# Dealing a transformer layer's units to slots in parts, with named PSUM banks

## The edit

Each unit now has a slot, and the first and last of its parts in that slot, so that a projection can be cut over two slots; units have another order and banks by name. MT and RT leave `ps_u` and join the row maxima in one stream of 18 items per group that uses the three `ps_m` banks by turns; maxima are dealt 3 + RT + ..., 5, 3 and MT + 3 to the four slots of a group. The selection's exponentials are issued tile by tile among the steps of slots 7 and 10. The SyncE queue issues MT's transfer ahead of others in a group's last slot, and keeps transfers of Q and K that end in its third slot for after that. Weights are split in the first pass (b = -2) or at the start, each as its own load lands; biases are folded later.

```diff
 UNITS = [
-    [("V3", 0)],
-    [("RT0", 0), ("OUT0", -1)],
-    [("OUT1", -1)],
-    [("MT1", 0), ("OUT2", -1), ("OUT3", -1)],
-    [("Q3", 0)],
-    [("RT1", 0), ("K3", 0), ("ZT0", 1)],
-    [("ZT1", 1), ("ZT2", 1), ("ZT3", 1)],
-    [("MT2", 0), ("Q0", 1)],
-    [("K0", 1), ("EX", 2)],
-    [("RT2", 0), ("Q1", 1)],
-    [("SEL0T", 2), ("CONV", 2)],
-    [("MT3", 0), ("K1", 1), ("XCT", 2)],
-    [("Q2", 1), ("EXT0", 2)],
-    [("RT3", 0), ("K2", 1), ("V0", 1)],
-    [("SEL1T", 2), ("V1", 1)],
-    [("MT0", 1), ("V2", 1), ("EXT1", 2)],
+    [("V3", 0, 0, 4), ("OUT0", -1, 0, 2)],
+    [("OUT0", -1, 2, 4), ("OUT1", -1, 0, 3)],
+    [("OUT1", -1, 3, 4), ("OUT2", -1, 0, 4)],
+    [("OUT3", -1, 0, 4), ("Q3", 0, 0, 1)],
+    [("Q3", 0, 1, 4), ("K3", 0, 0, 4)],
+    [("ZT0", 1, 0, 1), ("ZT1", 1, 0, 1), ("ZT2", 1, 0, 1), ("ZT3", 1, 0, 1)],
+    [("EX", 2, 0, 1), ("Q0", 1, 0, 4)],
+    [("K0", 1, 0, 4)],
+    [("CONV", 2, 0, 3)],
+    [("Q1", 1, 0, 4), ("SEL0T", 2, 0, 1)],
+    [("XCT", 2, 0, 1), ("K1", 1, 0, 4)],
+    [("Q2", 1, 0, 4), ("EXT0", 2, 0, 1)],
+    [("K2", 1, 0, 4)],
+    [("V0", 1, 0, 4), ("SEL1T", 2, 0, 1)],
+    [("V1", 1, 0, 4), ("EXT1", 2, 0, 1)],
+    [("V2", 1, 0, 4)],
 ]
-ORDER = [u for slot in UNITS for u in slot]
-BANK = {name: k % 2 for k, (name, _) in enumerate(ORDER)}
+ORDER = [(name, off) for slot in UNITS for name, off, first, _ in slot if first == 0]
+BANK = {"V3": 1, "OUT0": 0, "OUT1": 1, "OUT2": 0, "OUT3": 1, "Q3": 0, "K3": 1, "ZT0": 0, "ZT1": 1, "ZT2": 0, "ZT3": 1,
+        "EX": 0, "Q0": 1, "K0": 0, "CONV": 1, "Q1": 0, "SEL0T": 1, "XCT": 1, "K1": 0, "Q2": 1, "EXT0": 0, "K2": 1,
+        "V0": 0, "SEL1T": 1, "V1": 0, "EXT1": 1, "V2": 0}
-MAX_STEPS = [[(1, s) for s in range(4, 8)], [(1, s) for s in range(8, 12)], [(1, s) for s in range(12, 16)],
-             [(2, s) for s in range(0, 4)]]
+STREAM_SLOTS = [[("M", 1, 3), ("M", 1, 4), ("RT",), ("M", 1, 5), ("M", 1, 6), ("M", 1, 7)],
+                [("M", 1, s) for s in range(8, 13)],
+                [("M", 1, s) for s in range(13, 16)],
+                [("MT",), ("M", 2, 0), ("M", 2, 1), ("M", 2, 2)]]
...
-LN2_SLOT = [2, 4]
-NORM_SLOT = [4, 6, 9, 11]
-SIGN_SLOT = [5, 7, 10, 12]
-ROUTE_SLOT = [7, 9, 11, 14]
-PICK_SLOT = [8, 10, 13, 15]
-RELOAD_SLOT = 13
+LN2_SLOT = [3, 4]
+NORM_SLOT = [4, 6, 9, 12]
+SIGN_SLOT = [5, 7, 10, 13]
+ROUTE_SLOT = [7, 10, 11, 14]
+PICK_SLOT = [8, 11, 13, 15]
+RELOAD_SLOT = 14
+BASE_SLOT = [5, 7, 10, 13]
-GATHER_SLOT = 3
+GATHER_SLOT = 2
-SEL_NORM_SLOT = [10, 13]
-STATS_SLOT = [15, 1]
-LN1_SLOT = 2
-Z_SLOT = [3, 4]
-SEL_EXP_SLOT = [9, 12]
+SEL_NORM_SLOT = [9, 12]
+STATS_SLOT = [14, 0]
+LN1_SLOT = 1
+Z_SLOT = [2, 3]
+SEL_EXP_TILES[7] = {1: (0, 0), 3: (0, 1), 5: (0, 2), 6: (0, 3)}
+SEL_EXP_TILES[10] = {3: (1, 0), 4: (1, 1), 5: (1, 2), 6: (1, 3)}
+WEIGHT_SLOT = [8, 11, 13]
...
+def order_of_transfers():
+    slots, held = [], []
+    for t in range(SLOTS):
+        ends = [s for s in SLOT_STEPS[t] if s[0] in ("E", "MT", "RT")]
+        if t % KT == KT - 2:
+            now = [s for s in ends if s[1][0] not in "QK"]
+            held = [s for s in ends if s[1][0] in "QK"]
+        else:
+            first = [s for s in ends if s[0] == "MT"]
+            now = first + held + [s for s in ends if s[0] != "MT"]
+            held = []
+        slots.append(now)
+    return slots
...
+        def stream_bank(item):
+            return ps_m[:, STREAM.index(item) % M_BANKS, :]
...
+            def weight_parts(k):        # ScalarE, in WEIGHT_SLOT of b = -2
+                src, dst, by = ((prob, wq, SCORE_SCALE), (v, wk, 1.0), (attn_t, wv, 1.0))[k]
+                act.wait_ge(weight_in[k], 16)
+                a(dst[0][:, :, :], src[:, :, :], ACT.Copy, scale=by).then_inc(weight_hi, 1)
...
-                if kt == 0 and present(b):          # VectorE, at the slot's start
-                    recip_of_sums(b, g)
-                if kt == KT - 1 and present(mn):
-                    shift_parts(mn, mg)
+                if k == GROUP_ROWS - 1:             # VectorE, right behind the last maximum
+                    shift_parts(mn, mg)
+                if step == ("M", 2, 1) and present(next_group(b, g)[0]):
+                    recip_of_sums(*next_group(b, g))
```

More of the change, by code:

```diff
@@ L76 @@
 PARTS = {"Q": KT, "K": KT, "V": KT, "O": KT, "C": 3}
-MAX_STEPS = [[(1, s) for s in range(4, 8)], [(1, s) for s in range(8, 12)], [(1, s) for s in range(12, 16)],
-             [(2, s) for s in range(0, 4)]]
+STREAM_SLOTS = [[("M", 1, 3), ("M", 1, 4), ("RT",), ("M", 1, 5), ("M", 1, 6), ("M", 1, 7)],
+                [("M", 1, s) for s in range(8, 13)],
+                [("M", 1, s) for s in range(13, 16)],
+                [("MT",), ("M", 2, 0), ("M", 2, 1), ("M", 2, 2)]]
+STREAM = [x for slot in STREAM_SLOTS for x in slot]
@@ L99 @@
-SEL_EXP_SLOT = [9, 12]
+SEL_NORM_SLOT = [9, 12]
+STATS_SLOT = [14, 0]
+LN1_SLOT = 1
+Z_SLOT = [2, 3]
+SEL_EXP_TILES = [{} for _ in range(SLOTS)]
+SEL_EXP_TILES[7] = {1: (0, 0), 3: (0, 1), 5: (0, 2), 6: (0, 3)}
+SEL_EXP_TILES[10] = {3: (1, 0), 4: (1, 1), 5: (1, 2), 6: (1, 3)}
+WEIGHT_SLOT = [8, 11, 13]
 def interleave(a, b):
@@ L113, in order_of_slots @@
     for t in range(SLOTS):
-        parts = [("U", name, off, p) for name, off in UNITS[t] for p in range(PARTS.get(name[0], 1))]
-        maxima = [("M", *m) for m in MAX_STEPS[t % KT]]
+        parts = [("U", name, off, p) for name, off, first, end in UNITS[t] for p in range(first, end)]
+        maxima = STREAM_SLOTS[t % KT]
         rest = interleave(maxima[1:], parts)
@@ L136 @@
 SLOT_STEPS = order_of_slots()
+def order_of_transfers():
[11 more added lines that the diff above has]
+    return slots
+SP_UNITS = order_of_transfers()
 FRONT_LOADS = 6
@@ L304, in build @@
         const_in = sem("const_in")
-        weight_in = sem("weight_in")
+        weight_in = [sem(f"w{m}_in") for m in "qkvo"]
         weight_hi = sem("weight_hi")
@@ L394, in build @@
             freed[f"OUT{j}"] = (h2_ready, 4, j + 1)
-            freed[f"MT{j}"] = (shift_t_ready, 4, j + 1)
-            freed[f"RT{j}"] = (recip_t_ready, 4, j + 1)
         def wait_bank(pe, b, name):
@@ L408, in wait_bank, with stream_group, wait_stream @@
                     return
+        bias_rows = xf[:, 0, :].rearrange("p (k c) -> p k c", k=KT)
+        def stream_group(b, g, item):
+            if item[0] == "M":
+                return next_group(b, g, item[1])
+            return next_group(b, g) if item[0] == "MT" else (b, g)
+        def stream_bank(item):
+            return ps_m[:, STREAM.index(item) % M_BANKS, :]
+        def wait_stream(pe, b, g, item):
+            at, n, sg = STREAM.index(item) - M_BANKS, b, g
+            for _ in range(3 * len(STREAM)):
+                if at < 0:
+                    at, (n, sg) = at + len(STREAM), group_before(n, sg)
+                before = STREAM[at]
+                bn, bg = stream_group(n, sg, before)
+                if present(bn):
+                    group = G * bn + bg
+                    if before[0] == "M":
+                        wait(pe, exp_sum_ready, GROUP_ROWS * group + before[2] + 1)
+                    elif before[0] == "MT":
+                        wait(pe, shift_t_ready, group + 1)
+                    else:
+                        wait(pe, recip_t_ready, group + 1)
+                    return
+                at -= M_BANKS
         def unit_bank(name):
@@ L454, in _ @@
             for dst, name in weights:
-                sp.dma_start(dst[:, :, :], io[name].rearrange("(c p) n -> p c n", p=P)).then_inc(weight_in, 16)
+                sp.dma_start(dst[:, :, :], io[name].rearrange("(c p) n -> p c n", p=P)).then_inc(weight_in["qkvo".index(name[1].lower())], 16)
             for dst, src in loads:
@@ L509, in batch @@
                         recip_rows_in(b, t // KT)
-                    for kind, name, offset in [s for s in SLOT_STEPS[t] if s[0] == "E"]:
+                    for kind, *unit in SP_UNITS[t]:
+                        if kind == "MT":
+                            n, g = next_group(b, t // KT)
+                            if present(n):
+                                shift_rows(n, g)
+                            continue
+                        if kind == "RT":
+                            if present(b):
+                                recip_rows_out(b, t // KT)
+                            continue
+                        name, offset = unit
                         n = b + offset
@@ L525, in batch @@
                             to_stack(n, int(name[1]), "QK".index(name[0]))
[L526 to L531, removed]
+                    if t in BASE_SLOT and present(b - 1):
+                        n, r = b - 1, BASE_SLOT.index(t)
                         sp.wait_ge(base_ready, n * R + r + 1)
@@ L587, in unit @@
                     elif name[0] in "QKV":
+                        if isinstance(n, int) and n == 0 and j == 0:
+                            pe.wait_ge(weight_lo, "QKV".index(name[0]) + 1)
```

(126 more changed lines are left out.)

## The computation

```python
def tok(ids):                        # 16 x 512 ids -> 16 x 512 x 512
    x = transpose(emb_table[ids] * sqrt(128) + positional_encoding)
    xc = causal_conv(x, conv_w) + conv_b
    y0 = concat(x,  einsum('bjt,jk->bkt', softmax(x,  axis=1), spos0))
    y1 = concat(xc, einsum('bjt,jk->bkt', softmax(xc, axis=1), spos1))
    return concat(y0, y1)
def attn(x):                         # 16 heads of 32
    q, k, v = (x @ W.T + b for W, b in ((Wq, bq), (Wk, bk), (Wv, bv)))
    w = softmax(q @ k.T / sqrt(32))
    return (w @ v) @ Wout.T + bout
h = tok(x)
h = h + attn(layernorm(h))
h = h + routed_splines(layernorm(h))  # argmax of 8 clusters, then of 8 tiles; 8 values of a token changed
```

## Baseline

| what | value |
|---|---|
| time, median of 3 | 2290.16 us (2290.05 to 2292.41) |
| profiled execution's own time | 2289.66 us |
| its span | 2287.8 us |
| mean granted TensorE clock | 0.915 |
| TensorE (PE) busy | 1942.6 us, 85% |
| VectorE (DVE) busy | 1602.3 us, 70% |
| ScalarE (ACT) busy | 1560.2 us, 68% |
| GpSimd (POOL) busy | 766.0 us, 33% |
| chain that ended last, by engine | PE 53%, DVE 14%, issue 12%, ACT 9% |

### One profiled run, no edit

How to read it: one execution, slowest core, us unless ns; L and a number is a source line. 1 busy time by engine, 2 the same in 40 slices (tenths; PEclk the granted TensorE clock), 3 DMA queues, 4 the chain that set the end, 5 groups by cost and what they waited for, 6 DMA issues and landing times.

```text
span 2287.8 us, 36056 instructions
## 1 busy us (share of the span) xinstructions
PE 1942.6 (85%) x8044; PEld 1145.4 (50%) x8044; DVE 1602.3 (70%) x3402; ACT 1560.2 (68%) x3892; POOL 766.0 (33%) x1188
## 2 busy tenths in 40 slices
PE   3889988898989898898989898998989899982870
PEld 1555554554555555555555555555455555531660
DVE  4465777777787877777787868777687777675660
ACT  2488787778777787878777877778687777770100
POOL 1010424242332424242423323242414233245377
PEclk7899999999999999999999999999999998996555
DMA  3424252424243332424242434324242424220012
GB/s 130 97 61 117 59 128 57 102 63 108 70 102 84 91 101 65 121 52 116 60 103 63 106 80 99 92 68 119 52 121 56 101 62 107 60 77 19 1 2 2
DMA packets 120250, 181.36 MB, mean 79 GB/s; under 512 B 42896, under 2 KB 46864, under 8 KB 115984
## 3 DMA queue, kind: packets, MB, share of 16 engines
q1 hardware_dynamic: 108816, 175.32, 29.8%
q0 software_dynamic: 11264, 4.46, 1.9%
HBM read 43.60 MB, written 34.34 MB: 34 GB/s over the span
## 4 chain that ended last, share of the span: by engine, by line
PE 53%; DVE 14%; issue 12%; ACT 9%; SPq 5%; POOL 3%; DMA 2%; DVEq 1%; ACTq 0%; POOLq 0%
PE ps_u L567 14%; PE ps_u L620 10%; PE ps_t L652 8%; PE ps_m L644 7%; PE ps_v L665 6%; DVE minus_max L1081 3%; ACT ps_m L801 3%; POOL out_h L1312 3%; PE ps_u L601 2%; SPq L478 2%; SPq L475 2%; ACT prob L834 2%; ACT qk_hi L780 2%; PE ps_u L561 2%; PE ps_u L605 1%
## 5 line engine op out<-in xcount | busy, mean ns | idle before, releaser
L1081 DVE TENSOR_REDUCE minus_max<-ps_m 128x1 f32<-128x512 f32 x1024 | 688.9, 682 | 307.7 <-PE ps_m L644 298.5
L801 ACT ACTIVATE ps_m<-ps_m,minus_max 128x512 f32<-128x512 f32 x1024 | 677.2, 662 | 158.7 <-DVE minus_max L1081 155.3
L834 ACT ACTIVATE prob<-ps_t 128x512 f32<-128x512 f32 x1024 | 593.9, 594 | 242.9 <-PE ps_t L652 225.4
L644 PE MATMUL ps_m<-k_stack,q_stack 96*128 96x512 f32 x1024 | 482.1, 471 | 44.3 <-DMA k_stack<-k_stack 26.7
L652 PE MATMUL ps_t<-q_stack,k_stack 98*128 98x512 f32 x1024 | 482.0, 472 | 21.3 <-ACT prob L834 19.3
L652 PEld LDWEIGHTS ps_t<-q_stack,k_stack 98*128 98x128 f32 x1024 | 200.2, 196 | 324.8 <-issue 230.4
L665 PE MATMUL ps_v<-prob,v 128*32 128x512 f32 x2048 | 292.1, 619 | 0.4
L644 PEld LDWEIGHTS ps_m<-k_stack,q_stack 96*128 96x128 f32 x1024 | 199.7, 195 | 141.1 <-ACT ps_m L801 60.1
L1281 POOL TENSOR_TENSOR xf<-xf,onehot 128x512 f32<-128x512 f32 x64 | 77.2, 1207 | 573.5 <-DVE tile_idx L1024 573.5
L620 PE MATMUL ps_u<-wo,attn_t 128*128 128x512 f32 x512 | 247.3, 592 | 1.8 <-DVE attn_t L977 1.0
L801 ACT ACTIVATION_READ_ACCUMULATOR ps_m<-ps_m,minus_max 128x1 f32 x1024 | 211.2, 206 | 0.0
(11 more groups left out here) (195 smaller groups left out, 3268.7 us busy)
## 6 DMA issues: line engine op xcount, KB each, us to landing
q_stack<-qk_hi SPq DMA_DIRECT2D x256, 64.0 KB, 2.0
q_stack<-qk_lo SPq DMA_DIRECT2D x256, 64.0 KB, 2.0
q_stack<-q_stack SPq DMA_DIRECT2D x64, 256.0 KB, 3.4
k_stack<-qk_hi SPq DMA_DIRECT2D x256, 64.0 KB, 2.0
k_stack<-qk_lo SPq DMA_DIRECT2D x256, 64.0 KB, 2.0
k_stack<-k_stack SPq DMA_DIRECT2D x64, 256.0 KB, 3.0
recip<-recip_rows SPq DMA_DIRECT2D x256, 64.0 KB, 2.4
back_h<-out_h SPq DMA_DIRECT2D x64, 256.0 KB, 3.2
```

The source lines that it names most:

```text
L644: mm(ps_m[:, at % M_BANKS, :], q_stack[0:SCORE_ROWS, mg, i, qt * P:(qt + 1) * P], k_stack[0:SCORE_ROWS, mg, i, :], start=True, stop=True). ...
L801: a(bank, bank, ACT.Exp, bias=minus_max[:, g % 2, s:s + 1], accum_out=exp_sum[:, g % 2, s:s + 1]).then_inc(exp_sum_ready, 1)
L834: a(prob[:, i, :], ps_t[:, i % 2, :], ACT.Exp).then_inc(prob_ready, 1)
L1081: vec.tensor_reduce(minus_max[:, mg % 2, k:k + 1], ps_m[:, (GROUP_ROWS * mg + k) % M_BANKS, :], X_AXIS, ALU.max, negate=True).then_inc(max ...
```

## A guess before measuring

The prediction took TensorE, issuing in slot-table order and waiting for unready units, to bound the steady part, ScalarE and VectorE following closely. From 2290 us it took 70 for the batches and 12 for the start: 2208 us, range 2150 to 2264.

## Timing with the edit

The edit cost 1.4% of the run time.

The changed kernel takes 2323.15 us (median of 4 runs, 2319.71 to 2327.26) against 2290.55 us for the kernel before (median of its 4 runs in the same comparison): ratio 1.0142, 95% interval 1.0124 to 1.0159. The profiled execution has a span of 2322.1 us, 34.3 us more than before.

What follows compares the result with a forecast made beforehand.

Steps and rivals of the forecast that it cites:

- The gain at the start: Chain from last selection product to normalisation, 23.4 us: splitting weights in the pass before was to save 12 us.
- the gain per batch: Full batches: of 6.0 us TensorE waits a batch, 4.5 us gained; over 15.6 batches 70 us.
- the selection, the K stack and a bank that the second selection held: TensorE's waits over 1600 us: normalised selection 39.1 us, K stack's copy 23.4, copied selection 14.0; 76.5 us in all.
- some granted clock: In the full batches, a clock gain counted within the 4.5 us a batch, without its own size; granted clock was 0.96.
- its strongest way to the slower side: Maxima banks, 18 items a group for 16: 7.0 us a batch lost against 4.5 gained, 2317 us; slower by over 0.2%: 0.13.

## Afterwards

### Why the prediction was wrong

Forecast were 2208 us (2150 to 2264), 82 us gained; measured were 2323.15 us, 33 us lost. Of the 115 us between them some 32 were code placement; the other 83 are forecast gain that did not come.

**The main cause of the outcome was not in the prediction at all.** At each turn of the batch loop ScalarE stands for some 2.5 us between the branch and the loop's first instruction. In the changed kernel a second stop of 2.2 us follows right behind that instruction, although what it waits for is there: ScalarE stood 4.1 us ahead of the first exponential of a batch, 11 times, where it had stood 1.5 us, and 11 more instruction packets were moved. With four idle instructions put ahead of ScalarE's loop the stop was gone and the changed kernel took 2290.78 us, 32.4 less. With 125 put ahead of the same loop in the kernel before, it had the stop too and took 2325.66 us against 2292.35, 33.3 more. So nearly the whole loss against the kernel before is an accident of code placement: ScalarE's program ahead of the loop has become two instructions shorter by the trace's count (700 against 702), and the loop's first instruction has come to stand at the end of a piece of code. The Trainium skill, page "Runtime: NRT & Kernel Launch", section "Instruction fetch mechanics", says that a taken branch to code that is not held forces a fetch before the engine goes on; the trace agrees, with 2.5 us between branch and first instruction at every turn in both kernels. The blocks of 256 instructions (16 KiB) that this section of the Trainium skill gives do not fit ScalarE here, and the measurement decides: the packets are 8.2 KB, and the two places at which the second stop came lie 128 instructions apart.

**The gain at the start was right.** 12 us were forecast from splitting the weights in the pass before; the first batch's normalisation came at 41.94 us in place of 54.96, 13 us earlier. No run changed the weight splitting alone.

**The step that failed was the gain per batch**: 4.5 of the 6.0 us that TensorE waited per batch for the selection, the K stack and a bank that the second selection held (which the prediction took for its copy) were to stay gained, some granted clock included, 70 us in all. Those waits did go, all three. But with the code placement cured, the full batches still spanned 1954.8 us against 1939.4 before, 15 us more (in an execution 5.5 us above the median). Both terms of the step failed. Most of the waits came back elsewhere: over the full batches TensorE's listed waits fell from 172.9 to 157.4 us, 15.5 us or 1.0 us a batch and not 4.5. And the clock, which was to give a little, took more than that: the same matmuls kept TensorE busy 1794.2 us in place of 1763.9, 30.3 longer, with 204.8 us at 1.2 GHz in place of 146.8. (Over ten runs its mean granted clock was 0.902 to 0.913, over thirteen of the kernel before 0.912 to 0.918.)

The largest new wait is TensorE's for ScalarE to free one of the three maxima banks, 54.7 us between 400 and 2000 us where it had been 4.9; the low part of the transposed input is waited for 27.1 us in place of 14.4, and the shifts' transfer 11.8 us. The prediction named the crowded maxima banks as its strongest way to the slower side, and priced them at 7.0 us a batch by counting the added items. The mechanism was right, and the wait grew by about 3.9 us a batch; but what it cost hung more on the dealing than on the number of items. The wait itself only fell to 37.4 us when the dealing alone was changed: with the same 18 items dealt evenly to the slots, 5, 4, 4 and 5 in place of 6, 5, 3 and 4, the cured kernel took 2246.05 us, 44.7 less and 46.3 less than the kernel before. There the batches spanned 1908.5 us; TensorE's listed waits in them fell by 10.9 us more, and its busy time by 37.7, with 95.6 us at 1.2 GHz. The forecast counted waits by their sum and took the clock as a small extra; here it was the larger part, one way and the other.

Three things stay open: why TensorE was granted the lower clock for longer in the cured kernel, beyond the slots looked at; what the remaining waits of the even dealing would give; and the 6.9 us that the part after the last matmul with V grew by (228.4 to 235.3 us; with the placement cured 234.4). No run was made for these.

### What to carry to other kernels

When a loop's engine shows idle time without a releaser once per turn, compare the packets of the instruction queue before reading anything into the schedule: a difference of one packet per turn points to code placement, and a few idle instructions ahead of the loop test it. A wait that an edit removes may come back elsewhere where the engines waited for are nearly as full: here 76.5 us of waits went between 400 and 2000 us, but the sum of all that are listed fell only from 139.5 to 130.3 us (with the placement cured), and ScalarE and VectorE were each busy for about 75% of the time. And judge a dealing of work by the longest waits of TensorE and the granted clock around them, not by the sum of its waits alone.

### What the hardware showed unexpectedly

Four instructions that do nothing for the result moved a kernel by 32 us (2323.15 to 2290.78): without them ScalarE stood a second time at each loop turn, for 2.2 us, and one packet of code, 8.2 KB, more was moved per turn. And two dealings of the same work whose batches differed by 10.9 us in TensorE's listed waits (157.4 and 146.5 us) differed by 46.3 us in time: in the slot looked at, one wait of 1.79 us went with a granted clock of 0.83 over the slot, two waits of 0.2 us with 1.00.
